# Row buffers in the memory of the mask ring, and the first rows of the state-space layer prepared in the sweep's last run

**Profiler page.** How to read it: one execution, slowest core, us unless ns; L and a number is a source line. 1 busy time by engine, 2 the same in 40 slices (tenths; PEclk the granted TensorE clock), 3 DMA queues, 4 the chain that set the end, 5 groups by cost and what they waited for, 6 DMA issues and landing times. The chain is left out here.

```text
span 2323.1 us, 65284 instructions; the slowest of 8 cores (2287.6 to 2323.1 us)
## 1 busy us (share of the span) xinstructions
PE 2112.6 (91%) x28113; PEld 1845.7 (79%) x28113; DVE 2077.8 (89%) x3035; ACT 1854.9 (80%) x2445; POOL 227.1 (10%) x279
## 2 busy tenths in 40 slices
PE   5099999999999999999999999993779999989999
PEld 4099999999999999999999999993645555644565
DVE  6899999999999999999999999996888999782555
ACT  4399999999999999999999999973577888641211
POOL 0000000100010010001000000100334444400000
PEclk8599999999999999999999999997578999989887
DMA  8665765665756656766666566303132343379000
GB/s 255 177 191 177 210 200 201 204 190 201 202 181 209 210 185 199 203 206 186 201 203 199 185 215 201 121 2 109 56 93 79 96 129 104 90 237 317 26 5 5
DMA packets 157083, 375.06 MB, mean 161 GB/s; under 512 B 17189, under 2 KB 60965, under 8 KB 155514
## 3 DMA queue, kind: packets, MB, share of 16 engines
q1 hardware_dynamic: 153370, 369.10, 51.0%
q10 hardware_dynamic: 3424, 1.79, 0.4%
HBM read 361.52 MB, written 5.11 MB: 158 GB/s over the span
## 5 line engine op out<-in xcount | busy, mean ns | idle before, releaser
L697 ACT ACTIVATE att_side<-gat_left,gat_right 128x1024 fp8e4<-128x1024 f32 x1320 | 1384.4, 1137 | 35.7 <-DVE att_sel L791 35.1
L811 PE MATMUL att_ps_v<-gat_vals,att_sel 128*128 128x132 f16 x16384 | 1138.1, 221 | 99.1 <-DVE att_sel L791 92.5
L811 PEld LDWEIGHTS att_ps_v<-gat_vals,att_sel 128*128 128x128 fp8e4 x16384 | 1003.2, 97 | 108.4 <-DVE att_sel L791 102.6
L819 PE MATMUL att_ps_v<-gat_vals,gat_mask 128*128 128x132 f16 x8192 | 700.6, 220 | 0.0
L791 DVE TENSOR_TENSOR att_sel<-att_side,gat_mask 128x1024 uint32<-128x1024 uint32 x512 | 627.5, 1229 | 13.9 <-issue 3.3
L819 PEld LDWEIGHTS att_ps_v<-gat_vals,gat_mask 128*128 128x128 fp8e4 x8192 | 537.9, 96 | 0.0
L775 DVE TENSOR_SCALAR att_side<-gat_left,att_neg_right 128x1024 uint8<-128x1024 f32 x728 | 525.1, 755 | 0.0
L150 DVE TENSOR_SCALAR gat_mask<-gat_adjr 128x2048 uint8<-128x2048 f32 (+1 forms) x273 | 316.6, 1160 | 16.1 <-DMA gat_adjr<-in_adj_w_dram 9.6
L141 POOL TENSOR_TENSOR gat_adjr<-gat_adjr,gat_ident 128x128 f32<-128x128 f32 x64 | 55.4, 866 | 1432.4 <-DMA gat_adjr<-in_adj_w_dram 1432.4
L1070 DVE SCALAR_TENSOR_TENSOR ssm_cv<-ssm_raw,ssm_cw,ssm_cv 128x512 f32<-128x512 f32 x144 | 128.8, 895 | 3.0 <-ACT ssm_raw L1057 0.7
L2036 ACT ACTIVATE gnn_th<-gnn_ps_h 128x512 f32<-128x512 f32 (+1 forms) x48 | 28.6, 596 | 120.2 <-PE gnn_ps_h L2215 120.2
(11 more groups left out here) (300 smaller groups left out, 1964.9 us busy)
## 6 DMA issues: line engine op xcount, KB each, us to landing
gat_adjr<-in_adj_w_dram SPq DMA_DIRECT2D x512, 512.0 KB, 4.9
ssm_crow<-cum_d SPq DMA_DIRECT2D x64, 256.0 KB, 3.6
gnn_adjr<-in_adj_own_dram SPq DMA_DIRECT2D x16, 1024.0 KB, 8.9
gat_left<-left_t SPq DMA_DIRECT2D x120, 128.0 KB, 5.9
rows_wide<-in_adj_own_dram SPq DMA_DIRECT2D x12, 1024.0 KB, 8.8
ssm_erow<-cum_d SPq DMA_DIRECT2D x128, 64.0 KB, 2.7
gat_mask<-in_x_dram SPq DMA_DIRECT2D x4, 1024.0 KB, 12.0
att_d<-att_att SPq DMA_DIRECT2D x8, 512.0 KB, 5.7
```

Source lines behind the costliest of these rows:

```text
L697: op = nc.scalar.activation(side[:, step % SIDE_RING, hh, j % ST, :], left[:, run % 2, hh, :], ACT.Sigmoid, bias=right[:, t, h:h + 1], sca ...
L811: nc.tensor.matmul(ps[:, b, hh * HC:(hh + 1) * HC], sel[:, step % SEL_RING, hh, i, b * P:(b + 1) * P].bitcast(F8), vals[:, k * ST + i, pai ...
L819: return nc.tensor.matmul(ps[:, b, 0:COLS].rearrange("p (h x) -> p h x", h=HP)[:, :, HC // 2:HC], masks.place(mask, w * NT + t).squeeze(1) ...
```

**Timings so far.**

| | before |
|---|---|
| time, median of 3 runs | 2303.03 us (2301.23 to 2342.64) |
| profiled execution | 2324.88 us; span 2323.1 us on the slowest core |
| busy share of the span | PE 91%, DVE 89%, ACT 80%, GpSimd (POOL) 10% |
| spans of the 8 cores | 2287.6 to 2323.1 us |

**Reference program.**

```python
def _layernorm(x, axis=-1, eps=1e-05):
    m = jnp.mean(x, axis=axis, keepdims=True)
    v = jnp.var(x, axis=axis, keepdims=True)
    return (x - m) / jnp.sqrt(v + eps)
...
x = x + _L0_gnn_ref(_layernorm(x, axis=-1), adj, L0_gnn_W, L0_gnn_a_l, L0_gnn_a_r, L0_gnn_bias)
x = x + _L0_ffn_ref(_layernorm(x, axis=-1)[None], L0_ffn_W_in, L0_ffn_conv_w, L0_ffn_conv_b, L0_ffn_dt_bias, L0_ffn_A_log, L0_ffn_D, L0_ffn_norm_w, L0_ffn_W_out, L0_ffn_W_lin, L0_ffn_b_lin)[0]
x = x + _L1_gnn_ref(_layernorm(x, axis=-1), adj, L1_gnn_W)
x = x + _L1_ffn_ref(_layernorm(x, axis=-1)[None], L1_ffn_router_w, L1_ffn_w1, L1_ffn_w2, L1_ffn_w3)[0]
...
# in _L0_gnn_ref: logits, leaky relu, mask, softmax over j, then
out = jnp.einsum('ijh,jhd->ihd', attn, h).reshape(n, -1) + bias
out = jax.nn.silu(out)
return expmap0(out, C_CURV)   # tanh(|v|) * v / |v| for each row
# in _L0_ffn_ref: zxbcdt = x @ W_in; causal convolution; silu; chunked scan; norm; out @ W_out @ W_lin + b_lin
```

**Patch.** The ring of masks (68 slots of 1 KB in each partition) is now a view of one buffer, `both`, and so are the two row buffers `yo` and `xr` (32 KB each) and a spare part between them for the norms' small arrays. The loads of `x` and of the attention rows are issued in the last run of the sweep, each when the masks in its place were read for the last time. The last block's rows are not stored and loaded again; they are written to their place in `yo`. The norm's root, tanh and scale are taken in two parts, of 56 tiles and of 8. The first quarter is added and measured behind the last step's selection, its statistics are taken between two stages of the last block's rows, and four tiles of the second quarter are added as well. The weights are loaded by the SP queue instead of ACT's. `RowNorm` is moved and takes its small arrays from the spare part; its functions are otherwise the same.

```diff
+class RowNorm:
+
+
+    def __init__(self, nc, rows, xr, yo, spare):
+        NT = xr.shape[1]
+        self.nc, self.xr, self.yo = nc, xr, yo
+        self.stats = spare[:, 0:6 * NT].rearrange("p (t s) -> p t s", s=6)
+        self.mean, self.var, self.tmp, self.root, self.rstd, self.shift = (
+            spare[:, n * NT:(n + 1) * NT] for n in range(6, 12))
+        self.var_ready, self.rooted, self.shift_ready, self.hid_ready = (
+            rows.sem(n) for n in ("var_ready", "rooted", "shift_ready", "hid_ready"))
...
+class RowPrep:
+
+
+    def __init__(self, nc, s, xr, yo, norm, square):
+        NT = xr.shape[1]
+        self.nc, self.xr, self.att, self.norm, self.square = nc, xr, yo, norm, square
+        self.TQ = NT // ROW_QUARTERS
+        self.parts = (slice(0, NT - WT), slice(NT - WT, NT))
+        self.vn, self.tn = square, None
+        self.fac = s.sb("fac", [P, NT])
+        self.rows_in = [s.sem(f"rows_in{qt}") for qt in range(ROW_QUARTERS)]
+        self.vn_root, self.vn_ready, self.tn_ready, self.var_ready, self.rooted, self.chain = (
+            s.sem(n) for n in ("vn_root", "vn_ready", "tn_ready", "var_ready", "rooted", "chain"))
+
+    def take_norm(self, act, part):
+        cols = self.parts[part]
+        self.nc.scalar.activation(self.vn[:, cols], self.square[:, cols], ACT.Sqrt).then_inc(self.vn_root, 1)
+
+    def take_tanh(self, act, part):
+        cols = self.parts[part]
+        act.wait_ge(self.vn_ready, part + 1)
+        self.nc.scalar.activation(self.tn[:, cols], self.vn[:, cols], ACT.Tanh).then_inc(self.tn_ready, 1)
+
+    def limit_norm(self, dve, link, part):
+        cols = self.parts[part]
+        dve.wait_ge(self.vn_root, part + 1)
+        self.nc.vector.tensor_scalar(self.vn[:, cols], self.vn[:, cols], 1e-15, None,
+                                     ALU.max).then_inc(self.vn_ready, 1)
+        dve.wait_ge(self.vn_ready, part + 1)
+        link(self.nc.vector.reciprocal(self.fac[:, cols], self.vn[:, cols]))
+
+    def take_scale(self, dve, link, part):
+        cols = self.parts[part]
+        dve.wait_ge(self.tn_ready, part + 1)
+        link(self.nc.vector.scalar_tensor_tensor(out=self.fac[:, cols], in0=self.fac[:, cols], scalar=0.5,
+                                                 in1=self.tn[:, cols], op0=ALU.mult, op1=ALU.mult))
+
+    def add_rows(self, dve, link, lo, hi):
+
+        dve.wait_ge(self.rows_in[lo // self.TQ], 32)
+        for t in range(lo, hi):
+            op = self.nc.vector.scalar_tensor_tensor(out=self.xr[:, t, :], in0=self.att[:, t, :],
+                                                     scalar=self.fac[:, t:t + 1], in1=self.xr[:, t, :],
+                                                     op0=ALU.mult, op1=ALU.add)
+        link(op)
+
+    def measure_rows(self, link, stats, lo, hi):
+        for t in range(lo, hi):
+            op = self.nc.vector.bn_stats(stats[:, t, :], self.xr[:, t, :])
+        link(op)
+
+    def take_statistics(self, link, stats, qt):
+        n, tiles = self.norm, slice(qt * self.TQ, (qt + 1) * self.TQ)
+        row_statistics(self.nc, link, stats[:, tiles, :], n.mean[:, tiles], n.var[:, tiles], n.tmp[:, tiles])
+        self.nc.vector.tensor_scalar(n.tmp[:, tiles], n.var[:, tiles], LN_EPS, None,
+                                     ALU.add).then_inc(self.var_ready, 1)
+
+    def take_root(self, act, qt):
+        tiles = slice(qt * self.TQ, (qt + 1) * self.TQ)
+        act.wait_ge(self.var_ready, qt + 1)
+        self.nc.scalar.activation(self.norm.root[:, tiles], self.norm.tmp[:, tiles], ACT.Sqrt).then_inc(self.rooted, 1)
...
         vals = k.sb("vals", [P, NT, H, 2, 2, DV], FP16)
         ident = k.sb("ident", [P, P])
-        mask = k.sb("mask", [P, MASK_RING, WB], U8)
         left = k.sb("left", [P, 2, HP, WB])
         left_in = [[k.sem(f"left_in{u}_{hh}") for hh in range(HP)] for u in range(2)]
...
+MORE_ROWS = 4
+X_SLOT = (7 * 64 - 4) % MASK_RING
...
+        TQ = early.TQ
+        own_rows = early.att[:, NT - WT:NT, :]
+        spare = left[:, (RUNS - 2) % 2, 0, :]
+        early.tn = spare[:, 0:NT]
+        first_stats = spare[:, NT:7 * NT].rearrange("p (t s) -> p t s", s=6)
+
+        def last_mask(slot):
+
+            return (slot - (NW - 1) * NT) % MASK_RING
...
                     if w > 0 and pair == 0 and k == STEPS - 1:
                         store_rows(w - 1)
-                store_rows(NW - 1)
-                sp.wait_ge(att_out, 16 * NW)
+
+                def masks_read(t):
+                    wait_summed(sp, (RUNS - 1) * STEPS + t // ST)
+
+                for qt in range(ROW_QUARTERS):
+                    tiles = slice(qt * TQ, (qt + 1) * TQ)
+                    masks_read(last_mask(X_SLOT + (qt + 1) * TQ // 2 - 1))
+                    sp.dma_start(early.xr[:, tiles, :], x[:, tiles, :]).then_inc(early.rows_in[qt], 16)
+                for qt in range(ROW_QUARTERS):
+                    tiles = slice(qt * TQ, min((qt + 1) * TQ, NT - WT))
+                    masks_read(last_mask(tiles.stop // 2 - 1))
+                    sp.wait_ge(att_out, 16 * (tiles.stop // WT))
+                    sp.dma_start(early.att[:, tiles, :], att_d[tiles, :, :].rearrange("t p c -> p t c")
+                                 ).then_inc(early.rows_in[qt], 16)
...
-                    nc.scalar.activation(tanh, att[:, :, :], ACT.Square, scale=0.5).then_inc(squared, 1)
+                    nc.scalar.activation(tanh, own_rows if w == NW - 1 else att[:, :, :], ACT.Square, scale=0.5).then_inc(squared, 1)
...
                         take_squares(w - 1)
+                act.wait_ge(reduced, NW - 1)
+                early.take_norm(act, 0)
+                early.take_tanh(act, 0)
                 may_take(RUNS - 1)
                 for t in range(0, WT, TAKEN):
                     take_blocks(RUNS - 1, t)
                 take_tanh(NW - 1)
                 take_squares(NW - 1)
+                early.take_root(act, 0)
...
                                                 ALU.add).then_inc(att_ready, 1)
                     if stage == 1:
                         dve.wait_ge(tanh_done, w + 1)
-                        nc.vector.scalar_tensor_tensor(out=att[:, :, :], in0=tanh, scalar=1.0, in1=att[:, :, :],
+                        nc.vector.scalar_tensor_tensor(out=own_rows if w == NW - 1 else att[:, :, :], in0=tanh,
+                                                       scalar=1.0, in1=att[:, :, :],
                                                        op0=ALU.add, op1=ALU.mult).then_inc(silu_ready, 1)
...
+                link_rows = Chain(dve, early.chain)
                 work_out_sides(0, 0, 0)
                 for run, w, pair, k, step in steps():
+                    if step == TOTAL - 1:
+                        early.limit_norm(dve, link_rows, 0)
...
+                early.take_scale(dve, link_rows, 0)
+                early.add_rows(dve, link_rows, 0, TQ)
+                early.measure_rows(link_rows, first_stats, 0, TQ)
                 for stage in range(len(SUM_AT)):
                     put_together(RUNS - 1, stage)
-                for stage in range(len(ROWS_AT)):
-                    attended(NW - 1, stage)
+                attended(NW - 1, 0)
+                early.take_statistics(link_rows, first_stats, 0)
+                attended(NW - 1, 1)
+                early.add_rows(dve, link_rows, TQ, TQ + MORE_ROWS)
+                attended(NW - 1, 2)
+                early.links = link_rows.count
...
 
         with ExitStack() as ctx:
             s = Scope(nc, ctx, "ssmprep")
-            Q = 4
+            Q = ROW_QUARTERS
             TQ, BQ = NT // Q, NB // Q
-            att = yo
-            vn = s.sb("vn", [P, NT])
-            tn = s.sb("tn", [P, NT])
-            fac = s.sb("fac", [P, NT])
             xn = s.sb("xn", [P, 2, TB, C])
-            stats = s.sb("stats", [P, NT, 6])
-            mean = s.sb("mean", [P, NT])
-            var = s.sb("var", [P, NT])
-            tmp = s.sb("tmp", [P, NT])
-            root = s.sb("root", [P, NT])
-            rstd = s.sb("rstd", [P, NT])
-            shift = s.sb("shift", [P, NT])
+            mean, root, rstd, shift = norm.mean, norm.root, norm.rstd, norm.shift
             ones = s.sb("ones", [P, P])
             after = s.sb("after", [P, P])
             da = s.sb("da", [P, NT, HM])
...
 
                 @block.scalar
                 def _(act):
-                    nc.scalar.activation(vn[:, :], square[:, :], ACT.Sqrt).then_inc(vn_root, 1)
-                    act.wait_ge(vn_ready, 1)
-                    nc.scalar.activation(tn[:, :], vn[:, :], ACT.Tanh).then_inc(tn_ready, 1)
-                    for to, value in ((wz[:, :], w_zdt), (wx[:, :], w_xbc),
-                                      (cw[:, :, :], conv_w.rearrange("(g p) k -> p g k", p=P)), (cb[:, :], conv_b),
-                                      (dtb[:, :], dt_bias.partition_broadcast(P)), (al[:, :], a_log.partition_broadcast(P))):
```

(133 more changed lines are left out.)

12 lines of the change are left out of this document (6 added, 6 removed).

**Forecast.** DVE was taken to set the pace between sweep and scan; the second quarter's root moves from 1634.09 to 1614.6, 19.5 us earlier, and everything after it equally: 2303 - 19.5 = 2283.5, predicted as 2284 us, range 2274 to 2296.

**Effect.** Faster: a run takes 1.0% less time than it did.

The changed kernel took 2289.33 us (median of 11 runs, 2277.31 to 2317.52), the kernel before 2320.83 in the same sessions (11 runs, 2299.82 to 2343.8). The ratio is 0.9898, with a 95% interval of 0.9867 to 0.9928: 2303 x 0.0102 = 23.5 us less, and between 17 and 31 by the interval. The gain of the whole kernel is thus known roughly, and the stages are compared one by one here.

The account below looks back on a forecast made before the run.

Parts of the forecast that it names:

- The first quarter in the hole: End of the sweep: DVE's 4.29 + 3.19 us of adds and measurements, plus about 0.3 for the scale, fill its idle 7.68.
- The roots of the later quarters: Next stage, behind the second quarter's root: expected to keep their spacing, so all after moves by the same 19.5 us.
- The later end of the sweep: Sweep's end on DVE: about 2 us later, from 1.1 at the measurements and 0.9 for the statistics.
- the limit of the norms: DVE, ahead of the first quarter's adds: adds about 0.85 us, so the measurements end near 1592.6, 1.1 late.
- the statistics behind the tanh: Sweep's end: 1.9 us of statistics behind a ScalarE tanh that had held DVE for 1.1, so 0.9 more shows.
- the four early adds: Second quarter's adds done at the sweep's end: claimed hidden by the squares, leaving 12 adds (3.2 us) for the next stage.
- The start of the next stage: Border behind the sweep: next stage put near 1605.2 instead of 1603.14, moved only by the sweep's roughly 2 us delay.
- The clock as the way to the other side: Scan: earlier TensorE restart lowers its clock from 0.94 to 0.86, 27 us more, time 2310; slower by over 2% given 0.02.

**Why the prediction was right on the cause and mis-sized terms of its sum.**

The prediction forecast 2284 us, 19.5 under the 2303 of the kernel before, from loads hidden under the sweep's last run and the first quarter's work put into DVE's idle time. Measured were 2289.33 us against 2320.83 in the same sessions and a ratio of 0.9898 (0.9867 to 0.9928), which is 23.5 us of 2303, with 19.5 inside the interval. Direction and cause held. What failed is the end of the sweep and the border behind it: the sweep was to end 2.0 us later and ended 1.1 later, both terms of that being too large, and the 2.57 us from the last reduction to the next stage were kept, without a reason, where 1.73 were measured. All three errors made the forecast gain too small, by 1.7 us together.

**The main cause.** The wait for the loads is gone and the first quarter's work stands where DVE and ScalarE were idle. From the sweep's last selection to the scan the kernel before took 113.4 us and the changed one 90.7, medians of eight cores: 22.7 less, while the scan itself kept its length (328.1 and 326.5 us). With the loads moved and the last store dropped, and all of DVE's work left in its old place, the stretch took 105.5 us and the kernel 2294.26 us (ratio 0.9959). So 7.9 us come from these two, of which the store is about 1 (the border between the stages took 2.57 us with it and 1.51 here), and 14.8 from the work moved: 13.0 in front of the first turn, less 0.6 at the sweep's end, and the rest mostly in the stretch of turns, where part of it may be chance. With the shared memory alone the kernel took 2303.48 us, ratio 1.0006: it only makes room.

**The first quarter in the hole: held.** Adds and measurements last 4.29 and 3.19 us in either place. DVE had stood idle for 7.68 us before the last sums; now it comes to them 8.94 us after the start of the last selection, where it was 8.90. The roots of the later quarters kept their spacing of 11.1 and 11.75 us, so what the first one won was passed on.

**The later end of the sweep: mis-sized, 2.0 us forecast, 1.1 measured.** The prediction had the first quarter overrun the hole by 1.1 us, since the limit of the norms (0.85) delays it, and 0.9 more for the statistics behind the tanh. But DVE had waited 0.22 us for TensorE in the last step, which the norms filled: the last two selections are 3.22 us apart where they were 2.78, 0.44 more. With the 0.04 by which the sums then come later, the overrun is 0.5 and not 1.1. From the sums to the last reduction it was 9.04 us and is 9.68: 0.6 for the statistics and the four early adds, and not 0.9.

**The start of the next stage: missing from the sum, 0.84 us.** The prediction kept the old distance between the last reduction and the next stage. In the kernel before, the sweep's block ended only when the store of the last rows had landed, and the change drops that store: from the start of the reduction to the next stage 2.57 us (2.53 to 2.63 on the eight cores) became 1.71, and DVE is at work at 1.73. With the store and its wait put back alone it was 2.49 to 2.68 again, and the stretch from the last selection to the scan went from 90.7 to 92.0. The next stage begins 3.67 us after that store's issue in the kernel before (1599.47 to 1603.14) and 3.85 with it put back (1599.66 to 1603.51). The Trainium skill, "DMA: Bandwidth & Descriptors", section "Anatomy of one DMA", has a fixed cost of about 2 us for a DMA issued from GpSimd, most of it the confirmation that the last byte has landed. This store is issued by SP; its 3.67 us leave room for such a cost, but no run here separates it from the transfer.

With these errors taken out, 19.5 + 0.9 + 0.84 = 21.2, and the second quarter's root came 51.46 - 29.71 = 21.75 us nearer to the last selection, 21.3 when the 0.44 by which that selection is late is taken off.

**The stretch of turns: not in the sum, and partly chance.** From the first turn to the last copy the medians are 48.9 and 46.6. Among cores whose granted clock was 0.50 over the stretch it is 49.0 before (one core 48.9) and 48.5 after: half a microsecond. Two cores at 0.61 have 47.5 and 47.6 before, two 47.2 after. The rest is a matter of when the clock rises within it: 47.4 to 47.6 us on three cores before at 0.57 to 0.61, and 48.9 on a fourth at 0.57; with the change 45.4 to 46.1 on four cores at 0.54 to 0.58 and 47.2 on two at 0.61. With only the shared memory changed, one core at 0.57 also had 45.9 us. So up to 2 us of the difference of the medians may be chance, and two executions don't settle how much.

**The clock as the way to the other side: did not occur.** The prediction feared a scan at 0.86 of full clock, 27 us longer. Its stretch had 0.93 to 0.97 on the eight cores both before and after. Keeping TensorE busy in the hole with products that nobody reads held the clock at 1.00 up to the sweep's end, and the stretch up to the scan was 91.4 us against 90.7, so an idle TensorE at this border costs nothing that its clock could give back. What the clock does within the stretch of turns is the open part named above. The Trainium skill, "TensorE: Matmul & The Clock Gate", Part 1, says that the throttled level is the default and activity releases it. The idle stretch agrees (0.50 between the last reduction and the first turn on every core before and after). In the stretch of turns one core of the changed kernel had 0.50 while PE was busy for 42.06 of 48.50 us, so here the measurement decides, and it doesn't show what would have released it.

**What to carry to other kernels.**

At the border of two stages look for three things at once: buffers that could be loaded while the old stage still runs, an idle time of the bottleneck engine just before the border that can take the next stage's first work, and a transfer whose landing the border waits for. The loads and the dropped store brought 7.9 us here and the work behind them up to 14.8 more. The loads made the work movable, and most of it found a wait to fill: 16 adds and measurements, 7.48 us, DVE's hole of 7.68, and four more adds, 1.13 us, its wait of 1.12 for the squares. When a sum is worked out across such a border, anchor it at an instruction of each side, and ask of every wait that ends the old stage whether the change keeps it.

**What the runs showed of the hardware.**

- TensorE's granted clock stayed at 0.50 (1.2 GHz) for 48.5 us in which PE was busy for 42.06, on core 1 of the changed kernel; on core 2 it was 0.58 in the same stretch. With PE at 1.00 up to the sweep's end and spare products up to about the first turn, one core still had 0.50 there.
- A store of 512 KB that the code waits for at the end of a stage held the next one: from the start of the last reduction to ScalarE's first operation of the next stage 2.53 to 2.63 us before and 2.49 to 2.68 with the store put back, and 1.51 (loads moved alone) and 1.71 (whole change) without it.
- Loads of 4 MB of `x` and 3.5 MB of attention rows, into a buffer of which PE and DVE were still reading other slots, left the sweep's pace alone: the 32 intervals between the last selections together take 86.78 us on the median core before and 86.77 with the loads moved and nothing else put into the sweep. The changed kernel has 87.23, and the 0.45 more lie in the last interval (3.22 us against 2.78), where the norms stand.
